# Scores on row tiles with the mask written by ScalarE, root steps on GpSimd, layer norm on ScalarE, and new orders

### What does this kernel compute?

```python
def attn_layer(x, Wqkv, qs, ksc, Wo):           # 16 heads of 64
    q, k, v = split heads of (x @ Wqkv)
    q = l2norm(q) * qs;  k = l2norm(k) * ksc
    q = q * cos * scale + rotate_half(q) * sin * scale
    k = k * cos / scale + rotate_half(k) * sin / scale
    # windows of 32 tokens; each looks at its own and the window before: 32 queries x 64 keys
    sim = einsum('bhwie,bhwje->bhwij', bq, bk2) * 8.0
    sim = where((it < jb) | (it > jb + 32) | (jb == -1), -max, sim)
    out = einsum('bhwij,bhwje->bhwie', softmax(sim), bv2)
    return out @ Wo

def ffn_layer(x, g, bln, W1, b1, W2, b2):
    xn = (x - mu) / sqrt(var + 1e-05) * g + bln
    a, gate = split(xn @ W1 + b1)
    return a * gelu(gate) @ W2 + b2

for i in range(6):
    x = attn_layer(shift_tokens(x), ...) + x
    x = ffn_layer(shift_tokens(x), ...) + x
```

### Which lines change?

ScalarE writes the mask into the score banks with copies; TensorE's mask matmuls go, but for one set ahead of the stream. Both units of a group are computed by one call, 64 matmuls of 64 rows by 32 columns, and the two head halves of a row lie in different banks. q is copied once, to `qT`, like k. The mask's, the probabilities' and the values' layouts follow. Ten of twelve root steps of the q and k norms run on GpSimd, two stay on VectorE. The layer norm's scaling goes to ScalarE, with a bias from two more GpSimd steps. The copy of x is dropped, and b2 is an 86th row of W2's last piece. The softmax buffers are held per unit instead of two in turn. The bank tables and the orders of all engines are new. Cut to its core (`pair_pool` calls `norm_step` 2 to 11, `pair_dve` 0 and 1, `pair_act` `mask` and `l_norm`):

```diff
-NORM = 9
+NORM = 12
...
-SCORE_BANK = [[5, 7, 2, 6], [7, 0, 7, 1]]
+SCORE_BANK = [[2, 0, 3, 1], [5, 2, 2, 5]]
...
-        qd = [sb(f"qd{g}", [P, 4, NW, 2 * WIN]) for g in range(GROUPS)]
+        qT = [sb(f"qT{g}", [P, 4, T]) for g in range(GROUPS)]
...
@@ -972,24 +968,17 @@
 
         lift = lambda y: y[:, :, :, :].rearrange("p n h d -> p (n h d)")
 
-        def xt_copy(e, l, c):
-            it, b = l * B + c, c % B
-            e.wait_ge(b_xt.sem, b_xt.at(it, -1))
-            e.sem_inc(e_hold.sem, 1)
+        def xt_turn(e, l, c):
+
+            it, o = l * B + c, banks[XT_BANK[c % 2]]
             e.wait_ge(f_x.sem, f_x.at(l * FP + c // 2 - FP))
-            e.sem_inc(e_hold.sem, 1)
-            e.tensor_copy(xcur[:, :, :], xr[:, b * NT:(b + 1) * NT, :]).then_inc(b_xc.sem, 1)
-
-        def xt_turn(e, l, c):
-
-            it, o = l * B + c, banks[XT_BANK[c % 2]]
-            e.wait_ge(b_xc.sem, b_xc.at(it))
             lo, hi = slice(0, HALF), slice(HALF, M)
+            xc = xr[:, (c % B) * NT:(c % B + 1) * NT, :]
             for t in range(NT):
-                e.matmul(o[lo, t * P:(t + 1) * P], xcur[:, t, lo], ident, start=True, stop=True)
-            e.matmul(o[hi, 0:P], xcur[:, 0, hi], down, start=True, stop=True)
-            e.matmul(o[hi, P:T], xcur[:, 1, hi], down, start=True, stop=False, skip_group_check=True)
-            e.matmul(o[hi, P:T], xcur[:, 0, hi], wrap, start=False, stop=True, skip_group_check=True)\
+                e.matmul(o[lo, t * P:(t + 1) * P], xc[:, t, lo], ident, start=True, stop=True)
+            e.matmul(o[hi, 0:P], xc[:, 0, hi], down, start=True, stop=True)
+            e.matmul(o[hi, P:T], xc[:, 1, hi], down, start=True, stop=False, skip_group_check=True)
+            e.matmul(o[hi, P:T], xc[:, 0, hi], wrap, start=False, stop=True, skip_group_check=True)\
              .then_inc(b_xt.sem, 1)
 
         def xt_high(e, l, c):
...
@@ -1103,26 +1092,33 @@
 
 
             it = l * B + c
-            t, y, x_ = nt[:, 0, :], nt[:, 1, :], sx[:, :]
+            t, y, p, x_ = nt[:, 0, :], nt[:, 1, :], nt[:, 2, :], sx[:, :]
             if n == 0:
                 e.wait_ge(b_ss.sem, b_ss.at(it, QK - 1))
+                e.wait_ge(b_rs.sem, b_rs.at(it - 1, NORM - 1))
                 e.tensor_scalar(x_, sum8, 1e-24, ROOM, ALU.max, ALU.mult).then_inc(b_rs.sem, 1)
                 return
             e.wait_ge(b_rs.sem, b_rs.at(it, n - 1))
             if n == 1:
                 e.tensor_scalar(y.bitcast(I32), x_.bitcast(I32), -0.5, float(0x5F3759DF), ALU.mult, ALU.add)\
                  .then_inc(b_rs.sem, 1)
-            elif n in (2, 6):
-                e.scalar_tensor_tensor(t, y, 1.0, x_, ALU.mult, ALU.mult).then_inc(b_rs.sem, 1)
-            elif n in (3, 7):
-                e.scalar_tensor_tensor(t, t, 1.0 if n == 3 else -1.0, y, ALU.mult, ALU.mult).then_inc(b_rs.sem, 1)
+            elif n in (2, 8):
+                e.tensor_tensor(t, y, x_, ALU.mult).then_inc(b_rs.sem, 1)
+            elif n in (3, 9):
+                e.tensor_tensor(t, t, y, ALU.mult).then_inc(b_rs.sem, 1)
             elif n == 4:
-                e.scalar_tensor_tensor(t, t, -10.0 / 3.0, t, ALU.add, ALU.mult).then_inc(b_rs.sem, 1)
+                e.tensor_scalar(p, t, -10.0 / 3.0, None, ALU.add).then_inc(b_rs.sem, 1)
             elif n == 5:
-                e.scalar_tensor_tensor(y, t, 5.0, y, ALU.add, ALU.mult).then_inc(b_rs.sem, 1)
+                e.tensor_tensor(t, t, p, ALU.mult).then_inc(b_rs.sem, 1)
+            elif n == 6:
+                e.tensor_scalar(t, t, 5.0, None, ALU.add).then_inc(b_rs.sem, 1)
+            elif n == 7:
+                e.tensor_tensor(y, y, t, ALU.mult).then_inc(b_rs.sem, 1)
+            elif n == 10:
+                e.tensor_scalar(t, t, -1.0, 64.0 / 3.0, ALU.mult, ALU.add).then_inc(b_rs.sem, 1)
             else:
                 e.wait_ge(b_qn.sem, b_qn.at(it - 2, QK - 1))
-                e.scalar_tensor_tensor(rs[:, c % 2, :], t, 64.0 / 3.0, y, ALU.add, ALU.mult).then_inc(b_rs.sem, 1)
+                e.tensor_tensor(rs[:, c % 2, :], t, y, ALU.mult).then_inc(b_rs.sem, 1)
 
         def normalise(e, l, c, j):
             it = l * B + c
@@ -1138,7 +1134,7 @@
             e.wait_ge(b_qn.sem, b_qn.at(l * B + c, j))
             o = banks[TURN_BANK[c % 2][j]]
             for p in range(4):
-                i = e.transpose(o[:, p * P:(p + 1) * P], qn[:, j % 4, p * P:(p + 1) * P], ident)
+                i = flip(e, o, p, qn[:, j % 4, p * P:(p + 1) * P])
             i.then_inc(b_tr.sem, 1)
 
...
         def turn_copy(e, l, c, j):
@@ -1146,100 +1142,108 @@
             g, t, isk = j // 4, (j % 4) // 2, j % 2
             e.wait_ge(b_tr.sem, b_tr.at(it, j))
             if j % 4 == 0:
-                e.wait_ge(b_S.sem, b_S.at(it - 1, 2 * g + 1))
+                e.wait_ge(b_S.sem, b_S.at(it - 1, g))
             w = banks[TURN_BANK[c % 2][j]]
-            if isk:
-                e.copy(kT[g][:, :, WIN + t * P:WIN + (t + 1) * P],
-                       w.rearrange("p (h q) -> p h q", h=4)).then_inc(b_tc.sem, 1)
-            else:
-                for s in range(2):
-                    i = e.copy(qd[g][64 * s:64 * s + 64, :, 4 * t:4 * t + 4, WIN * s:WIN * s + WIN],
-                               w[64 * s:64 * s + 64, :].rearrange("p (h w q) -> p h w q", h=4, w=4))
-                i.then_inc(b_tc.sem, 1)
-
-        def scores(e, l, c, u):
-            it, g, s = l * B + c, u // 2, u % 2
-            if s == 0:
-                e.wait_ge(b_tc.sem, b_tc.at(it, 4 * g + 3))
-            o = banks[SCORE_BANK[c % 2][u]]
-            e.matmul(o, ident16[:, :], maskB[:, :], start=True, stop=False, skip_group_check=True)
-            for p2 in range(2):
-                for w in range(NW):
-                    lo = p2 * 256 + (w // 2) * 64
-                    i = e.matmul(o[64 * (w % 2):64 * (w % 2) + 64, lo:lo + 64],
-                                 qd[g][:, 2 * s + p2, w, :],
-                                 kT[g][:, 2 * s + p2, WIN * w:WIN * w + 2 * WIN],
-                                 start=False, stop=True, skip_group_check=True)
+            dst = kT[g][:, :, WIN + t * P:WIN + (t + 1) * P] if isk else qT[g][:, :, t * P:(t + 1) * P]
+            e.copy(dst, w.rearrange("p (h q) -> p h q", h=4)).then_inc(b_tc.sem, 1)
+
+        def mark_written(e):
+
+            for n in SCORE_BANKS:
+                e.matmul(banks[n], ident16[:, :], maskB[:, :], start=True, stop=True)
+
+        def mask(e, l, c, u):
+
+            e.copy(banks[SCORE_BANK[c % 2][u]], maskB[:, :]).then_inc(b_mk.sem, 1)
+
+        def scores(e, l, c, g):
+
+
+
+
+            it = l * B + c
+            e.wait_ge(b_tc.sem, b_tc.at(it, 4 * g + 3))
+            o = [banks[SCORE_BANK[c % 2][2 * g + h]] for h in range(2)]
+            e.wait_ge(b_mk.sem, b_mk.at(it, 2 * g + 1))
+            for k in range(4):
+                for a in range(2):
+                    lo = (2 * k + a) * 2 * WIN
+                    for j in range(4):
+                        w = 4 * (j // 2) + 2 * a + j % 2
+                        for h in range(2):
+                            r = slice(64 * h, 64 * h + 64)
+                            i = e.matmul(o[h][WIN * j:WIN * j + WIN, lo:lo + 2 * WIN],
+                                         qT[g][r, k, WIN * w:WIN * w + WIN],
+                                         kT[g][r, k, WIN * w:WIN * w + 2 * WIN],
+                                         start=False, stop=True, skip_group_check=True)
             i.then_inc(b_S.sem, 1)
 
         groups = lambda y: y.rearrange("p (n k) -> p n k", k=64)
 
         def row_max(e, l, c, u):
-            e.wait_ge(b_S.sem, b_S.at(l * B + c, u))
-            e.tensor_reduce(mx[:, u % 2, :], groups(banks[SCORE_BANK[c % 2][u]]), AX.X, ALU.max).then_inc(b_mx.sem, 1)
+            if u % 2 == 0:
+                e.wait_ge(b_S.sem, b_S.at(l * B + c, u // 2))
...
             i.then_inc(f_st.sem, 1)
@@ -1327,34 +1333,27 @@
         def l_root(e, l, q):
             it = l * FP + q
             e.wait_ge(f_st.sem, f_st.at(it, 1))
+            e.sem_inc(e_hold.sem, 1)
+            e.wait_ge(f_ln.sem, f_ln.at(it - 1))
             inverse_root(e, f_rs, it, frs[:, :], fmv[:, :, 1], fnt[:, :])
+            e.wait_ge(f_rs.sem, f_rs.at(it, 1))
+            e.tensor_tensor(fnb[:, :], fmv[:, :, 0], frs[:, :], ALU.mult).then_inc(f_rs.sem, 1)
+            e.wait_ge(f_rs.sem, f_rs.at(it, 2))
+            e.tensor_scalar(fnb[:, :], fnb[:, :], -1.0, None, ALU.mult).then_inc(f_rs.sem, 1)
 
         def l_norm(e, l, q):
             it = l * FP + q
-            e.wait_ge(f_rs.sem, f_rs.at(it, ROOT - 1))
+            e.wait_ge(f_rs.sem, f_rs.at(it, 3))
             e.wait_ge(f_lt.sem, f_lt.at(it - 1))
             for t in range(FT):
-                i = e.tensor_scalar(fln[:, t, :], fx[:, t, :], fmv[:, t, 0:1], frs[:, t:t + 1],
-                                    ALU.subtract, ALU.mult)
```

(341 more changed lines are left out.)

544 lines of the change are left out of this document (158 added, 386 removed).

### What does the profiler show before the change?

One profiled execution on the slowest core, in us unless ns is written; L12 is line 12 of the kernel. 1 busy time (PEld: TensorE's weight loads), 2 busy tenths in 40 slices (PEclk: granted clock), 3 DMA queues, 4 the chain that ended last, 5 costly groups with the idle time before them and its releaser, 6 DMA issues. The chain is left out here.

```text
span 1963.4 us, 54531 instructions
## 1 busy us (share of the span) xinstructions
PE 1874.6 (95%) x21027; PEld 1510.2 (77%) x21027; DVE 1643.9 (84%) x3362; ACT 1390.9 (71%) x2676; POOL 1378.3 (70%) x1394
## 2 busy tenths in 40 slices
PE   7999868999999999999999999999999999999996
PEld 5888747778777877887787788778778877877874
DVE  5887757898898888889888988988898898889873
ACT  4777736776777677777767777777777677677762
POOL 4777757776877677777768767777776687676661
PEclk8999989999999999999999999999999999999998
DMA  4000011110111111110101211011111101110100
GB/s 133 2 1 2 1 45 42 34 36 21 52 45 49 31 30 30 55 50 23 49 21 30 65 33 50 21 39 56 44 28 40 30 21 39 32 51 20 38 22 22
DMA packets 46293, 70.32 MB, mean 36 GB/s; under 512 B 15567, under 2 KB 29781, under 8 KB 46037
## 3 DMA queue, kind: packets, MB, share of 16 engines
q1 hardware_dynamic: 44564, 64.73, 11.3%
q10 hardware_dynamic: 1472, 2.10, 0.3%
HBM read 21.72 MB, written 1.05 MB: 12 GB/s over the span
## 5 line engine op out<-in xcount | busy, mean ns | idle before, releaser
L1094 POOL TENSOR_TENSOR ra<-ra,rb 128x512 f32<-128x512 f32 x384 | 487.6, 1282 | 70.1 <-DVE rb L1090 68.3
L1132 POOL TENSOR_TENSOR qn<-ra,rs 128x512 f32<-128x512 f32 x384 | 394.2, 1049 | 53.7 <-DVE rs L1125 53.7
L1206 POOL TENSOR_TENSOR pr<-pr,rl 128x512 f32<-128x512 f32 x192 | 200.4, 1044 | 268.2 <-DVE rl L1200 268.2
L1069 DVE TENSOR_REDUCE ss<-sq 128x8 f32<-128x512 f32 x384 | 259.5, 676 | 16.8 <-ACT sq L1058 11.6
L1196 DVE TENSOR_REDUCE sm<-pr 128x8 f32<-128x512 f32 x192 | 130.4, 679 | 13.9 <-ACT pr L1192 13.9
L1192 ACT ACTIVATE pr<-dif 128x512 f32<-128x512 f32 x192 | 121.5, 633 | 21.9 <-PE pT L1212 13.8
L1222 ACT COPY pt<-pT 64x512 f32<-64x512 f32 x144 | 83.0, 577 | 64.8 <-PE pT L1212 64.0
L1337 DVE TENSOR_SCALAR early<-fx,fmv,frs 128x128 f32<-128x128 f32 x96 | 69.5, 783 | 43.0 <-POOL frs L322 43.0
L1240 PE MATMUL pS<-pt,vs 128*64 128x64 f32 x1536 | 101.8, 229 | 0.4 <-ACT pt L1222 0.4
L1240 PEld LDWEIGHTS pS<-pt,vs 128*64 128x64 f32 x1536 | 77.4, 137 | 29.5 <-issue 28.5
L492 POOL TENSOR_TENSOR ra<-ra,rb 128x512 f32<-128x512 f32 x64 | 81.5, 1291 | 24.9 <-DVE rb L488 24.9
(11 more groups left out here) (346 smaller groups left out, 6224.6 us busy)
## 6 DMA issues: line engine op xcount, KB each, us to landing
vs<-v SPq DMA_DIRECT2D x96, 384.0 KB, 3.3
wqkvA<-in_L_ffn_Wqkv SPq DMA_DIRECT2D x18, 512.0 KB, 5.0
vs<-v SPq DMA_DIRECT2D x96, 64.0 KB, 3.0
woB<-in_L_ffn_Wo SPq DMA_DIRECT2D x6, 512.0 KB, 4.0
w<-in_L_ffn_W SPq DMA_DIRECT2D x6, 341.0 KB, 2.9
out<-x SPq DMA_DIRECT2D x4, 256.0 KB, 2.3
x<-in_L_attn_x SPq DMA_DIRECT2D x1, 768.0 KB, 8.2
w<-in_L_ffn_W SPq DMA_DIRECT2D x12, 64.0 KB
```

Source lines behind the costliest of these rows:

```text
L1069: e.tensor_reduce(ss[:, j, :], sq[:, j % 2, :].rearrange("p (h d) -> p h d", d=DB), AX.X, ALU.add).then_inc(b_ss.sem, 1)
L1094: e.tensor_tensor(ra[:, j, :], ra[:, j, :], rb[:, j % 2, :], ALU.add).then_inc(b_ad.sem, 1)
L1132: e.tensor_tensor(qn[:, j % 4, :].rearrange("p (h d) -> p h d", d=DB), ra[:, j, :].rearrange("p (h d) -> p h d", d=DB), rs[:, c % 2, 8 * j ...
L1206: e.tensor_tensor(y, y, rl[:, s, :].unsqueeze(2).to_broadcast([P, 8, 64]), ALU.mult).then_inc(b_pn.sem, 1)
```

### How fast was the old version?

| | |
|---|---|
| median of 3 runs | 1964.57 us (1964.4 to 1967.45) |
| the profiled execution's own time | 1965.16 us |
| its span | 1963.4 us |
| TensorE matmul (PE) busy | 1874.6 us, 95% |
| TensorE weight load (PEld) busy | 1510.2 us, 77% |
| VectorE (DVE) busy | 1643.9 us, 84% |
| ScalarE (ACT) busy | 1390.9 us, 71% |
| GpSimd (POOL) busy | 1378.3 us, 70% |
| mean granted clock of TensorE | 0.987 |

### What happened to the run time?

Faster: a run takes 4.2% less time than it did.

The kernel after takes 1883.26 us (median of 4 runs, 1877.49 to 1885.56) against 1965.14 us before (4 runs); the ratio is 0.9578, interval 0.9566 to 0.9589. The profiled execution spans 1879.3 us.

What follows compares the result with a forecast made beforehand. The prediction took TensorE to bound the block layers, busy 1487.8 of 1500 us. From 1964.6 us it took 86 us saved on the scores and added 7 us of new waits: 1885 us, range 1800 to 1970 us.

Steps and rivals of the forecast that it cites:

- The direction: Whole kernel: faster by over 0.2% at chance 0.80, within 0.2% at 0.04, slower at 0.16.
- the mechanism: Block layers: TensorE bounds; dropping masks and faster score records save 0.9 us a group, 3.6 us a pair.
- The rate of the small matmuls: Scores on TensorE, eight tiles: 15 ns a record, 128 records in 1.9 us a group, 86 us saved over 24 pairs.
- The new waits: TensorE waiting on masks and the longer root chain: about 0.3 us a pair, 7 us.
- GpSimd, right that it is off the path: GpSimd gains twenty small steps of perhaps 0.3 us, loses x copies and bias, stays near 55 us a pair.
- VectorE, a misread term: VectorE loses 14 root steps of about 0.62 us, 9 us a pair, and the layer norm's four steps; off the path.
- ScalarE, right: ScalarE, off the path: eight 0.59 us masks a pair against eight 0.58 us q half copies returned; 26% free.

### Why was the prediction right, and where two of its terms were wrong?

The prediction was 1885 us and the kernel took 1883.26 us. The direction and the mechanism held; that the number fits so well is partly luck, because two terms were mis-sized in opposite directions: TensorE's busy time fell by 137 us where 86 were forecast, and its idle time rose by 53 us where 7 were.

- **The main cause.** TensorE bounds the kernel, and the change took 137.4 us of busy time from it (1874.6 to 1737.2 us). Nearly all is the scores: a group of two units with its masks went from 2.82 to 1.41 us in the groups looked at, and 96 x 1.41 us is 135 us. That TensorE's time still decides was shown by giving some back: with six mask matmuls ahead of each group the kernel took 1997.62 us, 114 us more for 125.5 us more of TensorE's busy time, and with two of them 1941.1 us, 58 us more, of which 43.9 us are busy time and the rest idle time.
- **The rate of the small matmuls, mis-sized.** The prediction took 15 ns a record on the eight tiles, and 86 us of saving. The trace has 11 ns, counted as the prediction counts, to the start of the next work (1.41 us for 128), and the saving was about 135 us. What the forecast lacked is how the rate goes with the number of tiles at work. From start to start the records came 30 ns apart on the two column tiles of 128 rows of the kernel before, 13 ns apart with the two row halves issued one after the other, so on four tiles at a time (1.82 us a group), and 10 ns apart on eight.
- **The new waits, mis-sized the other way.** The prediction allowed 7 us. TensorE's idle time rose by 53.3 us (88.8 to 142.1 us): about 40 us over the 23 pairs of the steady stream and 13 us before its first layer norm.
- **What the new idle time is.** 22.5 us of it is time in which TensorE waits for nothing that the profile shows (2.3 to 24.8 us), above all in the values' matmuls (14.5 us) and in the scores (7.7 us). The reason is the supply of instructions. A group of scores is now 64 matmuls of two records, each with a weight load: 256 instructions used up in 1.3 us. With the scores issued twice the kernel took 2274.55 us, 391 us more, with 237 us of such time and 96 more transfers of the instruction queue of 16.4 KB, one for each 256 instructions added; as much TensorE time added in 12 instructions a group, by the six mask matmuls, cost 114 us, with 29.6 us of such time. So it is the number of instructions and not the time of TensorE that cost the rest. The trace of the kernel after shows the same reason by itself. Its instructions on TensorE (matmuls, weight loads and semaphore waits, numbered in order of start) make 216 blocks of 256, as many as the instruction queue has packets, and 23 of its 24 such waits stand before the 194th or 195th instruction of a block; with two mask matmuls ahead of each group 36 of 37 do (47.0 us in all), with the scores issued twice all 127. Without the wait, the quickest 256 instructions between two of these places took 2.0 us in the kernel after and 7.7 us in the kernel before, which has no such wait there. The Trainium skill, "Runtime: NRT & Kernel Launch", section "Instruction fetch mechanics", says that instructions come in blocks of 16 KiB, 256 instructions, and that the fetch is hidden because dispatch is slower. The size agrees with the transfers here (3.54 MB in 216); that it stays hidden does not hold for these matmuls.
- **GpSimd, right that it is off the path.** It went to 84% of the steady stretch, near the prediction's 55 us a pair (52.5 us). Without eight of its ten root steps, 124.5 us less work, the kernel took 1879.31 us, within the spread of the kernel after. So its load is not what limits the kernel.
- **VectorE, a misread term.** The prediction put each root step at about 0.62 us from the last one of the chain (625 ns). The other six of the seven steps that left VectorE take 0.22 us, so the seven are about 2 us and not 4.3 us. It also called the relief off the path. In the kernel before it was (TensorE waited 1.5 us for VectorE in 23 pairs), but in the new orders it counts: with the root steps put back on VectorE in one block the kernel took 1951.52 us, 68 us more, although VectorE was busy only 82% of the steady stretch. The block holds VectorE for 1.7 us a batch, and TensorE waited 62.7 us, against 3.1 us without it, for the two instructions of VectorE that stand behind the two blocks of a pair. A block in another place could cost less; that was not tried.
- **ScalarE, right.** Its busy time hardly moved (1390.9 to 1402.3 us): the mask copies and the layer norm took up what the halved q copies gave.

What stays open: the orders and bank tables changed with everything else, and no run took them alone, nor the new scores in the old orders. In the steady stream about 15 of the 40 us of new idle time are such waits for nothing the profile shows; the other 25 us lie in waits for VectorE, GpSimd and ScalarE that were not tested one by one.

### What carries over to other kernels?

When one engine is nearly full, price each change by its time on that engine, and read the rate of small matmuls from how many array tiles they can share, not from the present rate. Then look at what the freed time leaves behind: the next waits took back 53 of 137 us here. Count instructions as well as time: the faster the matmuls, the sooner a block of instructions is used up. Busy share did not tell which helper engine matters: GpSimd at 84% could lose work for nothing, while a 1.7 us block on VectorE at 82% cost 68 us, since TensorE waited for what stood behind it.

### What was unexpected of the hardware?

Matmuls of 64 rows by 32 columns with 64 moving columns ran at 10 ns a record over eight tiles. The Trainium skill, "TensorEngine Tiling (Array Packing)", section "Instruction Overhead", gives each matmul an overhead of about 60 cycles. At 2.4 GHz that would be 25 ns, an estimate from the page's figure; in this trace it does not show between different tiles, whose records start 10 ns apart or less at a granted clock of 1.00.

At that rate instructions became the scarce thing. In the kernel after, where a group of scores takes 256 in a row, TensorE stood still 24 times for nothing that the profile shows, 23 times at the same place in a block of 256 instructions. With 512 in a row it stood still 127 times, all at that place, for 1.72 us in the group shown.
